# Attention's last 14 steps, the group norm's mean and the experts' gates in another order

## The edit

The last 14 steps (114 to 127) are written out as a list of calls in place of the generated order. The block with the last maxima (15) gets its two extra rows through four products against an identity and a copy by VectorE, where it had a transpose, a copy by ScalarE and a DMA. The outputs of blocks 13 and 14 are copied out of PSUM, and divided by their denominators out of PSUM, by VectorE, where ScalarE copied and GpSimd divided. The transposes of the last block's output come before the first projection, and a copy comes before the first statistics. In the group norm the mean is subtracted in the projections' PSUM banks by products of an identity with the negated mean; the mean and the bias's part of it come from one-column products, ScalarE squares the offset, and `gn_b` is added to `x_sb` ahead of time. 37 of the 39 filler products (`keep_warm`) of that stretch go. In the experts the gates of each next pair are spread right behind a pair of expert products, two at a time. Some declarations, semaphores and the bookkeeping of jobs, which follow from this, are left out below.

```diff
-NORM_GROUPS = ((0, 5), (5, 10), (10, 13), (13, 14), (14, 15))
+NORM_GROUPS = ((0, 5), (5, 10), (10, 13))
+LATE = LAST - 2
-WIDE_BANKS = (0, 2, 4)
+WIDE_BANKS = (0, 4, 2)
...
+                    elif blk == LAST:
+                        pe.wait_ge(S["late_row_in"], h + 1)
...
-            def rows_of_max(blk):
+            def rows_of_max(blk, bank):
 
                 pe.wait_ge(S["max_split"], blk + 1)
-                bank = st_free(("max_r", blk, 0))
                 for t in range(HT):
                     last = nc.tensor.matmul(psum[:, bank, t * P:(t + 1) * P], max_wide[:, t, :], ident_r[:],
                                             start=True, stop=True, skip_group_check=True)
-                last.then_inc(S["st_full"], 1)
+                return last
+
+            def first_rows(blk):
+                rows_of_max(blk, st_free(("max_r", blk, 0))).then_inc(S["st_full"], 1)
...
+            def units(first, end):
+
+                for u in range(first, end):
+                    for h in range(2):
+                        scores(u, h)
+
+            def late_output(blk):
+
+                if blk == LATE:
+                    pe.wait_ge(S["late_row_in"], 2)
                 else:
-                    for u, h in s[:TOGETHER]:
-                        scores(u, h)
-                    if rows_within(g) is not None:
-                        maxima_to_rows(rows_within(g))
-                    for u, h in s[TOGETHER:]:
-                        scores(u, h)
-                    for i in range(PAIRS_OF):
-                        after_pair(p + i)
-
+                    pe.wait_ge(S["late_normed"], blk - LATE)
+                output_to_tokens(blk, WIDE_SMALL).then_inc(S["late_t_full"], 1)
+
+            units(first_wide, first_wide + 2)
+            values_until(2 * (first_wide - 2))
+            units(first_wide + 2, first_wide + 3)
+            values_until(2 * (first_wide - 1))
+            pe.wait_ge(S["st_done"], wide_at)
+            rows_of_max(LAST, WIDE_SMALL).then_inc(S["late_rows_full"], 1)
+            units(first_wide + 3, first_wide + 4)
+            values_until(2 * first_wide)
+            units(first_wide + 4, first_wide + 5)
+            values_until(2 * (first_wide + 1))
+            units(first_wide + 5, first_wide + 7)
+            late_output(LATE)
+            values_until(2 * (first_wide + 3))
+            units(first_wide + 7, first_wide + 9)
+            values_until(2 * (first_wide + 5))
+            units(first_wide + 9, first_wide + 10)
+            values_until(2 * (first_wide + 6))
+            units(first_wide + 10, first_wide + 12)
+            values_until(2 * (first_wide + 8))
+            late_output(LATE + 1)
+            units(first_wide + 12, UNITS)
+            values_until(2 * (first_wide + 11))
             attn_to_channels(0)
             values_until(2 * UNITS)
+            output_to_tokens(LAST, ATTN_T_BANKS[1]).then_inc(S["last_full"], 1)
             project(0)
-            output_to_tokens(LAST, ATTN_T_BANKS[1]).then_inc(S["last_full"], 1)
             attn_to_channels(1)
             attn_to_channels(2)
             project(1)
...
-            keep_warm(10, PV_BANK)
+            def column(bank, left, right, start, stop):
+                return nc.tensor.matmul(psum[:, bank, 0:1], left, right, start=start, stop=stop, skip_group_check=True)
+
+            def subtract_mean(i):
+
+                first, end = PIECES[i]
+                n = (end - first) * P
+                nc.tensor.matmul(psum[:, PROJ_BANKS[i], 0:n], ident, neg_mean[:].broadcast_to([P, n]),
+                                 start=False, stop=True, skip_group_check=True).then_inc(S["centred"], 1)
+
+            pe.wait_ge(S["off_avg_ready"], 1)
+            for bank in (4, 0):
+                column(bank, off_avg, cols_sb[:, 1:2], True, False)
+            keep_warm(2, PV_BANK)
             pe.wait_ge(S["mean_ready"], 1)
-            nc.tensor.matmul(psum[:, 4, 0:1], neg_avg, mean_b[:], start=True, stop=True).then_inc(S["mean_full"], 1)
-            keep_warm(7, PV_BANK)
-            pe.wait_ge(S["dev_ready"], 1)
-            nc.tensor.matmul(psum[:, 5, 0:1], avg, dev[:], start=True, stop=True).then_inc(S["var_full"], 1)
-            keep_warm(22, PV_BANK)
+            column(4, off_avg, mv[:, 0:1], False, True).then_inc(S["off_full"], 1)
+            column(0, neg_avg, mv[:, 0:1], False, True).then_inc(S["mean_full"], 1)
+            column(5, avg, mv[:, 1:2], True, False)
+            pe.wait_ge(S["off_sq_ready"], 1)
+            column(5, avg, off_sq[:], False, True).then_inc(S["var_full"], 1)
+            pe.wait_ge(S["neg_mean_ready"], 1)
+            for i in (1, 2, 0):
+                subtract_mean(i)
...
-            broadcasts(4, 6)
-            experts(0)
-            experts(2)
-            broadcasts(6, 10)
-            experts(4)
-            experts(6)
-            broadcasts(10, 14)
-            expert_bias(1)
-            experts(8)
-            experts(10)
-            broadcasts(14, 16)
-            experts(12)
-            experts(14)
+            broadcasts(4, SCALED)
+            for first in range(0, len(MOE), B):
+                if first == len(MOE) // 2:
+                    expert_bias(1)
+                experts(first)
+                broadcasts(first + SCALED, min(first + SCALED + B, len(MOE)))
...
-            for blk in range(len(BLOCKS) - NORM_LAG, LAST):
-                normalize(blk)
...
+                if blk == LAST:
+                    act.wait_ge(S["late_t_full"], 1)
+                elif blk >= 2:
...
+            act.wait_ge(S["off_full"], 1)
+            nc.scalar.activation(off_sq[:], psum[:, 4, 0:1], ACT.Square).then_inc(S["off_sq_ready"], 1)
             act.wait_ge(S["eps_ready"], 1)
             act.wait_ge(S["var_full"], 1)
             nc.scalar.activation(root[:, 0:1], psum[:, 5, 0:1], ACT.Sqrt, bias=eps_col[:]).then_inc(S["root_ready"], 1)
 
-            act.wait_ge(S["aff_ready"], 1)
-            nc.scalar.activation(aff[:, 0:NH], psum[:, PROJ_BANKS[0], :], ACT.Identity,
-                                 bias=shift[:], scale=gain[:]).then_inc(S["affine_done"], 1)
...
-            for blk in range(len(BLOCKS) - NORM_LAG, LAST):
-                denominators(blk + NORM_LAG)
+
+            def late_copy(blk):
+
+                dve.wait_ge(S["pv_done"], TT * (blk + 1))
+                dve.wait_ge(S["st_full"], st_index["out_t", blk - 2, 0] + 1)
+                V.tensor_copy(o_sb[:, blk % 2, :], psum[:, PV_BANK, 0:QB]).then_inc(S["o_copied"], 1)
+
+            def divided(blk, bank):
+
+                b, pp, qh = BLOCKS[blk]
+                o = psum[:, bank, 0:QT * P].rearrange("p (t h v) -> p t h v", t=HT, h=2)
+                link(V.reciprocal(rden[:, blk % TOKEN_RING, :, :], o[:, :, :, DH]))
+                return V.tensor_tensor(attn[:, qh * HT:(qh + 1) * HT, b, pp * 2 * DH:(pp + 1) * 2 * DH]
+                                       .rearrange("p t (h d) -> p t h d", h=2), o[:, :, :, 0:DH],
+                                       rden[:, blk % TOKEN_RING, :, :].rearrange("p t (h o) -> p t h o", o=1)
+                                       .broadcast_to([P, HT, 2, DH]), ALU.mult)
+
+            def late_normalize(blk):
+
+                dve.wait_ge(S["late_t_full"], blk - LATE + 1)
+                dve.wait_ge(S["normed"], blk + 1 - TOKEN_RING)
+                divided(blk, WIDE_SMALL).then_inc(S["late_normed"], 1)
+
+            late_copy(LATE)
+            dve.wait_ge(S["late_rows_full"], 1)
+            b, pp, qh = BLOCKS[LAST]
+            for h in range(2):
+                at = HEAD_AT * h + TOP_ROW
+                V.tensor_copy(qop[at:at + SPLIT, b * PP + pp, qh * NH:(qh + 1) * NH],
+                              psum[at:at + SPLIT, WIDE_SMALL, :]).then_inc(S["late_row_in"], 1)
+            late_normalize(LATE)
+            late_copy(LATE + 1)
+            dve.wait_ge(S["rep_full"], len(CHUNKS))
+            dve.wait_ge(S["qk_full"], HALVES)
+            dve.wait_ge(S["v_full"], 2)
+            dve.wait_ge(S["st_full"], st_index["qk", 1, 0] + 1)
+            V.tensor_scalar(x_sb[:], x_sb[:], cols_sb[:, 3:4], None, ALU.add).then_inc(S["x_shifted"], 1)
+            late_normalize(LATE + 1)
...
             copy_channels(0)
             dve.wait_ge(S["last_full"], 1)
-            b, pp, qh = BLOCKS[LAST]
-            o = psum[:, ATTN_T_BANKS[1], 0:QT * P].rearrange("p (t h v) -> p t h v", t=HT, h=2)
-            dve.wait_ge(S["normed"], LAST)
-            link(V.reciprocal(rden[:, LAST % TOKEN_RING, :, :], o[:, :, :, DH]))
-            V.tensor_tensor(attn[:, qh * HT:(qh + 1) * HT, b, pp * 2 * DH:(pp + 1) * 2 * DH]
-                            .rearrange("p t (h d) -> p t h d", h=2), o[:, :, :, 0:DH],
-                            rden[:, LAST % TOKEN_RING, :, :].rearrange("p t (h o) -> p t h o", o=1).broadcast_to([P, HT, 2, DH]),
-                            ALU.mult).then_inc(S["last_normed"], 1)
```

(139 more changed lines are left out.)

## The program it belongs to

```python
# L0: softmax attention over the pixels, 8 heads of 8, then a group norm over the channels
q, k, v = proj(Wq, bq), proj(Wk, bk), proj(Wv, bv)
attn = softmax(einsum('bhnd,bhmd->bhnm', q, k) * dh ** -0.5)
out = einsum('bhnm,bhmd->bhnd', attn, v)             # heads joined
out = einsum('bnc,dc->bnd', out, Wo) + bo
og = out by 8 groups of 8 channels
og = (og - mean(og)) * rsqrt(var(og) + 1e-5)
x = og * gn_w + gn_b + x
# L1: four layers of linear attention, 8 heads, then 8 experts of which two are taken
t = tokens of x
Z = layernorm(t)
for i in range(4):
    Z = Z + sum_j einsum('bnm,bmi->bni', Z Qij Z^T, Z Vij^T) / n / 8
t = t + Z
z = layernorm(t)
p, e = top_k(softmax(z @ router_w + router_b), 2); p = p / sum(p)
t = t + sum_k p_k * (z @ expert_w[e_k] + expert_b[e_k])
```

## Where the time went without the edit

| what | before |
|---|---|
| time, median of 3 (lowest, highest) | 250.0 us (248.63, 250.01) |
| the profiled execution's own time, and its span | 248.91 us, 247.1 us |
| TensorE (PE) busy | 233.5 us, 94% |
| VectorE (DVE) busy | 197.2 us, 80% |
| ScalarE (ACT) busy | 176.3 us, 71% |
| GpSimd (POOL) busy | 45.9 us, 19% |
| the chain that ended last, by engine | PE 80%, DVE 11%, issue 3%, ACT 2% |
| granted TensorE clock, all 40 slices | 9 tenths or more of full speed |

### Profiler output for the unedited kernel

The page is one execution under the profiler, slowest core; times in us unless marked ns, Lnnn a source line. Parts: engine busy times, 40 slices in busy tenths (PEclk is TensorE's granted clock), DMA queues, the critical chain, the costliest instruction groups (busy, mean ns, idle before and its releaser), DMA issues.

```text
span 247.1 us, 6315 instructions
## 1 busy us (share of the span) xinstructions
PE 233.5 (94%) x2409; PEld 128.6 (52%) x2410; DVE 197.2 (80%) x422; ACT 176.3 (71%) x364; POOL 45.9 (19%) x84
## 2 busy tenths in 40 slices
PE   7999999999999999999999999998898998889894
PEld 6455464555555555545555555553444885558410
DVE  2799798999999999999999999999003683359673
ACT  2644639898999899989999889989797122329610
POOL 6974079200000020000002200001000000000440
PEclk9999999999999999999999999999999999999999
DMA  4005400162032030350300000000000000000002
GB/s 138 0 27 196 123 5 3 42 218 59 15 88 68 24 89 23 92 197 4 98 4 3 1 4 1 4 4 0 4 1 3 1 0 3 3 0 0 4 0 85
DMA packets 6102, 10.10 MB, mean 41 GB/s; under 512 B 2240, under 2 KB 3840, under 8 KB 5944
## 3 DMA queue, kind: packets, MB, share of 16 engines
q1 hardware_dynamic: 6072, 9.70, 13.1%
HBM read 6.84 MB, written 2.62 MB: 38 GB/s over the span
## 4 chain that ended last, share of the span: by engine, by line
PE 80%; DVE 11%; issue 3%; ACT 2%; DMA 1%; POOL 1%; DVEq 0%; SPq 0%; ACTq 0%; POOLq 0%
PE psum L586 24%; PE psum L491 16%; PE psum L525 16%; DVE half_max L1230 5%; PE psum L624 3%; PE psum L556 2%; PE psum L862 2%; PE psum L455 1%; PE psum L771 1%; PE psum L549 1%; DMA wqk_sb<-in_wqk 1%; PE psum L543 1%; PE psum L467 1%; PE psum L761 1%; PE psum L750 1%
## 5 line engine op out<-in xcount | busy, mean ns | idle before, releaser
L1230 DVE TENSOR_REDUCE half_max<-psum 128x1 f32<-128x512 f32 x256 | 157.1, 682 | 4.4 <-PE psum L491 3.8
L1060 ACT ACTIVATE probs<-psum 128x512 f32<-128x512 f32 x228 | 120.2, 604 | 13.9 <-PE psum L525 11.3
L491 PE MATMUL psum<-kop,qop 64*128 64x512 f32 x256 | 87.2, 440 | 0.3 <-DVE kop L1202 0.2
L525 PE MATMUL psum<-qop,kop 64*128 64x512 f32 x256 | 83.7, 440 | 0.5 <-ACT qop L1065 0.4
L586 PE MATMUL psum<-probs,v_aug 128*32 128x256 f32 (+1 forms) x1296 | 72.6, 340 | 1.0 <-ACT o_sb L1049 1.0
L525 PEld LDWEIGHTS psum<-qop,kop 64*128 64x128 f32 x256 | 39.4, 184 | 21.0 <-ACT probs L1060 10.7
L586 PEld LDWEIGHTS psum<-probs,v_aug 128*32 128x32 f32 x1296 | 32.7, 109 | 33.5 <-issue 21.9
L491 PEld LDWEIGHTS psum<-kop,qop 64*128 64x128 f32 x256 | 40.5, 184 | 16.4 <-DVE half_max L1230 9.2
L972 POOL CAST max_part<-negmax 128x8 fp32r<-128x8 f32 x14 | 2.6, 189 | 98.6 <-issue 85.1
L1056 ACT ACTIVATE probs<-psum 128x1024 f32<-128x1024 f32 x14 | 13.6, 1034 | 1.0 <-PE psum L525 0.9
L1012 POOL TENSOR_TENSOR early<-probs,early 128x512 f32<-128x512 f32 x4 | 5.1, 1272 | 48.4 <-ACT probs L1156 48.3
(11 more groups left out here) (186 smaller groups left out, 193.3 us busy)
## 6 DMA issues: line engine op xcount, KB each, us to landing
parts_scratch<-early SPq DMA_DIRECT2D x4, 512.0 KB, 3.2
qop<-parts_scratch SPq DMA_DIRECT2D x28, 64.0 KB
vt_sb<-in_vt SPq DMA_DIRECT2D x1, 1024.0 KB, 4.8
kop<-parts_scratch SPq DMA_DIRECT2D x14, 64.0 KB
kop<-parts_scratch SPq DMA_DIRECT2D x28, 32.0 KB
x_sb<-in_x SPq DMA_DIRECT2D x2, 256.0 KB, 3.1
q_pair<-in_q_pairs SPq DMA_DIRECT2D x1, 512.0 KB, 3.4
qop<-max_row SPq DMA_DIRECT2D x28, 4.0 KB
```

What stands on the lines that cost most here:

```text
L491: last = nc.tensor.matmul(psum[:, m % MAX_BANKS, :], qop[at, b * PP + pp, qh * NH + t * P:qh * NH + (t + 1) * P], kop[at, b * PP + pp, c * ...
L525: last = nc.tensor.matmul(psum[:, bank, :], kop[at, b * PP + pp, mt * P:(mt + 1) * P], qop[at, b * PP + pp, qh * NH:(qh + 1) * NH], start= ...
L1060: last = nc.scalar.activation(probs[:, n % P_RING, h, :], psum[:, bank, :], ACT.Exp, scale=SCALE)
L1230: V.tensor_reduce(half_max[:, i, c, h * HT + t:h * HT + t + 1], psum[:, m % MAX_BANKS, :], AX_X, ALU.max, negate=True).then_inc(S["slot_fr ...
```

## Timing with the edit

The edit saved 1.6% of the run time.

| what | before | after |
|---|---|---|
| time, median of 4 each (lowest, highest) | 249.66 us (248.63, 250.01) | 245.35 us (244.82, 245.47) |
| ratio after to before, 95% interval | | 0.9844 [0.9815, 0.9874] |
| the profiled execution's own time, and its span | 248.91 us, 247.1 us | 245.45 us, 243.6 us |

A forecast was written before the change was run, and what follows sets the result against it. It saw TensorE and ScalarE nearly full in the steps, one chain in the norm, and a gate wait in the experts. Gains of 1.4 + 0.2 + 0.9 + 0.7 = 3.2 us take 250.0 to 246.8 us, range 244.9 to 248.6.

The forecast's parts named there:

- Steps: Last attention steps: of TensorE's 2.24 us of waits for maxima and ScalarE's copies, 1.4 us expected back.
- Transposes and statistics: Behind the last attention steps: the new order of the last transposes and statistics gives perhaps 0.2 us.
- Norm: Chain from statistics to first centred tile: shift, shifted input and filler shorten it, subtraction delays it; net 0.9 us.
- The first: Group norm, ahead of the variance product: of 0.79 us in which filler keeps TensorE from it, about 0.4 goes.
- The second: Group norm: the mean subtraction over 1,024 columns costs about 2.2 us; its end delays the first centring by about 0.2.
- Experts: Expert products: broadcasts by pairs shorten a 0.46 us gate wait; with smaller waits, less more switches, 0.7 us.
- The clock, the way to slower, 252 us: Group norm: less filler may halve the clock before centring, stretching TensorE's chains some 5 us; slower by over 1%: 0.09.

## Review

### Why the prediction was right, and where its terms were not

**The main cause** of the measured 249.66 to 245.35 us is that TensorE's work reaches the end sooner in three stages, each measured by putting that part alone back. In the last 14 attention steps with the projection behind them it gains 1.55 us: TensorE's waits in the steps, for the last maxima and for two copies by ScalarE, went from 2.24 us to 0.20. In the group norm it gains 1.28 us: TensorE ran filler there, and what became shorter is the chain of small operations from the statistics to the first centred tile, 4.35 to 3.07 us. In the experts it gains 1.07 us: TensorE's waits for scaled gates went from 1.1 us to 0.2. The sum, 3.9 us, agrees with the 4.0 us by which the two kernels differed when both ran again on one chip. The 4.3 us of the first measurement are not all shown to be the change: two of the four executions of before took 250.0 us, and in the later runs the executions of before that took 250.0 to 250.14 us all had a mean granted clock of 0.99, where the 22 at 1.00 took 248.33 to 249.44; the clock of those two isn't on record.

The prediction said 246.8 us, from 3.2 us in four terms taken off 250.0; the time fell within its range. Three of the terms were too small and one a little too large, and the mechanism was wrong in part of one.

**Steps (first exponential over two heads to the end of the last value product), predicted 1.4 us, measured 1.27.** The step was that TensorE's 2.24 us of waits go in part. It holds: 0.20 was left. That 2.04 us less waiting brought only 1.27 means 0.77 us more of other work. Four row products, 0.66 us together, in place of one transpose of 0.28, which the prediction had named, make 0.38 of it. The rest isn't isolated; the trace after shows TensorE alternating more often between scores and values, where one step at a time takes it 1.00 us, from 174.67 to 175.67, and two steps together 1.67 us, from 178.70 to 180.37. With ScalarE making the two copies again, the piece took 15.66 us for 15.30; so VectorE's copies gave 0.36 us. The other 0.9 goes to the new order, the rows by products and the division by VectorE, which were not taken apart.

**Transposes and statistics, predicted 0.2, measured 0.27.** The size was right. They were put back only together with the steps, and the piece was then that of before (4.74 us for 4.72); which of the two orders made it isn't shown.

**Norm (end of the statistics' aggregate to the first centring product), predicted 0.9, measured 1.28.** That the shift and the shifted input leave the chain was right: from the root to the first centring product 2.71 us became 1.86. Two steps failed. The first said that fillers held TensorE and some 0.4 us would go with them. From the aggregate to the root 0.43 us did go, but that the size came out is luck: the kernel before, without those seven fillers, took 1.62 us there in place of 1.64. By the traces, what went are VectorE's operations in line, an addition, a difference and a product, for which the new chain has one square by ScalarE; they were put back only with the whole norm. The chain of waits had named the filler, since TensorE ran it up to the next product; but the operand of that product came only at 194.34 us, and the product began at 194.51. The second said that the subtraction's end would delay the centring by 0.2 us. It was priced well, 1.98 us for the 2.2 expected, but it began ahead of the root, at 193.04 us, and ended at 195.02, just before the first tile was ready at 195.10.

**Experts, predicted 0.7, measured 1.07.** The cause was right: with the old order alone put back the stretch from the first spread of gates to the last additions took 13.21 us again for 12.14, with TensorE's waits of 0.9 us for VectorE and 0.2 for GpSimd. The term was too small because it took off a cost for more switches, and that cost did not show: of 1.1 us of waits 0.9 went, and the piece gained 1.07.

**The clock, the way to slower, 252 us.** The prediction's rival was that with so little filler the granted clock falls to half ahead of the centring and costs some 5 us. It did not happen in the four executions behind the measured time, whose mean granted clock was 1.00. But in one of five later executions of the same kernel the clock did fall there: the subtraction took 3.65 us for 1.98 and the norm 4.41 for 3.07. In the norm it fell in four of the six traces with the new norm (4.41, 4.37, 4.25 and 4.47 us for the piece; 3.07 and 3.06 in the others), and in none of the three with the old one and its fillers (4.35, 4.35 and 4.33). A fall there costs 1.2 to 1.4 us and not 5: in all four traces TensorE was listed as busy through it, and the clock was at 1.00 again within a microsecond of the first centring product. That is still the norm's whole gain of 1.28 us, which hangs on the clock staying up. That the fillers had kept it up is not shown. By the mean clock of every execution on record, 8 of 40 with the old norm had 0.993 or lower, and 7 of 24 with the new one, besides the six of a kernel in which a longer wait for the maxima stood ahead; where in the program it fell is known for the traced ones alone. What decided between executions with the same instructions isn't shown either. The Trainium skill (TensorE: Matmul & The Clock Gate, Part 1: The HAM clock gate) says that the clock has two levels and that how busy TensorE has been sets which; the 0.50 and 1.00 of the windows agree with the two levels.

### What to carry to other kernels

Where two engines are both nearly full, look for the instruction that stands first in the queue and waits for a late result, and put ready work ahead of it: here a wait of 1.27 us for maxima went, with rows and copies that other engines make. A line in the chain of waits tells who was last, not what taking it away is worth; look in the timeline for the runner-up, which here made seven fillers, named with 0.79 us, worth 0.02 us. Put a piece of the change back alone and compare pieces of the trace: they repeated to 0.05 us when the clock was the same, whole times only to about one us. Look at the granted clock of each execution before explaining a time: here a fall took a stage's whole gain back, 4.41 us for 3.07 with nothing edited.

### What was not expected of the hardware

GpSimd's small cast, 128 by 8 elements, took 0.75 us when VectorE's addition of a column to 128 by 1,024 float32 in SBUF began 0.05 us ahead of it, and 0.19 us when that addition stood elsewhere. With it came a longer wait of TensorE, 1.81 us for 1.27, and a fall of the clock behind that wait; the steps took 18.76 us for 16.56. The Trainium skill (SBUF — State Buffer, Who interferes with whom) says that such VectorE operations can take a pair of ports that GpSimd shares, for the whole instruction, and that the other then fully blocks; the trace agrees in so far as the cast ended 0.05 us behind the addition, at 173.23 and 173.18 us. In the kernel after the same addition runs at 181.85 us, with GpSimd idle.

The granted clock fell to half inside a stretch in which TensorE was listed as busy nearly throughout. With the experts' order put back, TensorE's busy time was 1.00 us of 1.00 in the window in which the clock first showed 0.60, and 0.98, 1.00, 0.84 and 0.86 in the four ahead of it. In the kernel after the same five windows of the stage had 1.00, 0.98, 1.00, 0.82 and 0.88, and the clock stayed at 1.00.

Float32 products whose moving operand is one column repeated took about as long as ones with stored columns: the subtraction over 1,024 columns took 1.98 us, the projections over the same columns 1.04 + 1.13 us.
